# Moving loads, stores and steps in a four-layer kernel of cross attention and feed-forward experts

### What is the reference?

```python
x = x + _L0_xattn_ref(_layernorm(x), ctx, ctx, ...)   # 16 heads, causal
x = x + _L0_ffn_ref(_layernorm(x), ...)               # 8 experts, each takes its 512 best rows of 4096
x = x + _L1_xattn_ref(_layernorm(x), ctx, ctx, ...)   # 16 heads, masked; only the 32 best keys count
x = x + _L1_ffn_ref(_layernorm(x), ...)               # weights rounded to -1, 0, 1, rows to 8 bits
x = x + _L2_xattn_ref(_layernorm(x), ctx, ...)        # 16 heads
x = x + _L2_ffn_ref(_layernorm(x), ...)               # rows rounded to 8-bit floats, weight of 8 bits
x = x + _L3_xattn_ref(_layernorm(x), ctx, ctx, ...)   # one head, causal
x = x + _L3_ffn_ref(_layernorm(x), ...)               # 2 of 8 experts per row, and a shared one
```

### Which lines change?

- SP's loop over the early products of layer 1 now stands ahead of the four stores of x, `raw(0)`, the mask and layer 2's 8-bit weight.
- `load_cross` takes a part: Wk and Wv, counted by a semaphore of their own (`w1k`, `w2k`), then Wq, then Wo. Early products wait only for the first two. Layer 1's weights are still loaded at the same place, in this order. Of layer 2, Wk, Wv and Wq are loaded at the end of the second stage, after SP has waited for the last product of the last expert; only Wo is left to the third stage.
- POOL's first two scatters of an expert wait for DVE's first half alone.
- x's first piece is issued first in the third stage; pieces 2 and 3 get the times -1 and 8 in place of -12 and -11.
- All times in `TIMES` are new.

The diff; of `TIMES` the lines of ACT and some of PE and DVE are left out:

```diff
--- before.py
+++ after.py
@@ -324,7 +324,8 @@
         for h in range(1, 8, 2):
             sp.e.dma_start(self.BD[16 * h:16 * h + 16, 16 * h:16 * h + 16], c.a["L0_W1"]).then_inc(sig("a_w"), 16)
         walk(self.order, {"load_x": load_x, "fetch": fetch, "empty": empty, "ahead": lambda e: experts.load_expert(sp, e)})
-        load_cross(c, sp, 1)
+        for part in range(3):
+            load_cross(c, sp, 1, part)
         sp.wait_ge(sig("a_xs"), 16 * 12)
 
     def gpsimd(self, g):
@@ -642,18 +643,6 @@
         sp.wait_ge(sig("f_sct"), 16)
         sp.e.dma_start(self.S2, self.sc_d.rearrange("e (b j) -> (e b) j", b=16)).then_inc(sig("f_sct"), 16)
         sp.wait_ge(sig("f_sct"), 32)
-        for i in range(4):
-            sp.e.dma_start(self.acc_v[:, 8 * i:8 * i + 8, :], c.x[:, 8 * i:8 * i + 8, :]).then_inc(sig("f_acc"), 16)
-
-        def raw(i):
-            sp.wait_ge(sig("f_qd"), i)
-            src = a[("gT", "uT", "dT")[i]].rearrange("(k p) n -> p k n", p=128)
-            sp.e.dma_start(self.raw.rearrange("p (k n) -> p k n", k=src.shape[1]), src).then_inc(sig("f_qr"), 16)
-
-        raw(0)
-        sp.e.dma_start(self.mk[0:16, :], a["mask"]).then_inc(sig("f_mk"), 16)
-        sp.e.dma_start(self.w8.rearrange("p (k n) -> p k n", k=2),
-                       a["w8T"].bitcast(U8).rearrange("(k p) n -> p k n", p=128)).then_inc(sig("f_mk"), 16)
         for i, m in enumerate(EARLY1):
             sp.wait_ge(sig("f_kev"), i + 1)
             sp.e.dma_start(c.kv_d[0][i], self.KV[i % 4]).then_inc(sig(f"f_kes{i % 4}"), 16)
@@ -661,6 +650,18 @@
             if m // 8 not in [k // 8 for k in EARLY1[i + 1:]] and j < len(self.early_b):
                 sp.wait_ge(sig("f_kep"), i + 1)
                 context(j)
+        for i in range(4):
+            sp.e.dma_start(self.acc_v[:, 8 * i:8 * i + 8, :], c.x[:, 8 * i:8 * i + 8, :]).then_inc(sig("f_acc"), 16)
+
+        def raw(i):
+            sp.wait_ge(sig("f_qd"), i)
+            src = a[("gT", "uT", "dT")[i]].rearrange("(k p) n -> p k n", p=128)
+            sp.e.dma_start(self.raw.rearrange("p (k n) -> p k n", k=src.shape[1]), src).then_inc(sig("f_qr"), 16)
+
+        raw(0)
+        sp.e.dma_start(self.mk[0:16, :], a["mask"]).then_inc(sig("f_mk"), 16)
+        sp.e.dma_start(self.w8.rearrange("p (k n) -> p k n", k=2),
+                       a["w8T"].bitcast(U8).rearrange("(k p) n -> p k n", p=128)).then_inc(sig("f_mk"), 16)
         for e in range(2, 8):
             self.load_expert(sp, e)
             if e >= 6:
@@ -672,6 +673,9 @@
         sp.e.dma_start(c.mask_d, self.mq[0:16, :]).then_inc(sig("f_qw"), 16)
         sp.e.dma_start(c.tiny_d, self.mt[0:16, 2:3]).then_inc(sig("f_qw"), 16)
         sp.wait_ge(sig("f_qw"), 48)
+        sp.wait_ge(sig("f_dnp"), 16)
+        load_cross(c, sp, 2, 0)
+        load_cross(c, sp, 2, 1)
         for i in range(2):
             sp.wait_ge(sig(f"sa{i}"), 16 * 4 * 4)
 
@@ -709,12 +713,12 @@
 
         def scatter(e):
             ix = self.IX[e % 4][0]
-            g.wait_ge(sig("f_ys"), 2 * e + 2)
             if e == 0:
                 g.wait_ge(sig("f_acc"), 64)
             else:
                 g.wait_ge(sig(f"sa{(e - 1) % 2}"), 64 * ((e - 1) // 2 + 1))
             for i in range(4):
+                g.wait_ge(sig("f_ys"), 2 * e + 1 + i // 2)
                 g.e.indirect_dma_start(
                     out=self.acc_d, out_offset=bass.IndirectOffsetOnAxis(ap=ix[:, i:i + 1], axis=0),
                     in_=self.YS[e % 2][:, i, :], in_offset=None,
@@ -816,7 +820,7 @@
             made += 1
             j = self.early_b.index(m // 8)
             _, wk, wv, _ = cross_weights(c, 1)
-            p.wait_ge(c.sig("w1"), 64)
+            p.wait_ge(c.sig("w1k"), 32)
             p.wait_ge(sig(f"f_kc{j % 2}"), 16 * (j // 2 + 1))
             p.wait_ge(sig("f_xT"), B)
             p.wait_ge(sig("f_kev"), i - 2)
@@ -1152,15 +1156,18 @@
                 v.wait_ge(sig("f_qd"), e - 3)
 
 
-def load_cross(c, sp, layer):
+def load_cross(c, sp, layer, part):
+
 
     a = c.a
     if layer == 1:
         srcs = (a["L1_Wq"], a["L1_Wk"], a["L1_Wv"], a["L1_Wo"])
     else:
         srcs = (a["L2_Wq"], a["L2_Wkv"][:, 0:1024], a["L2_Wkv"][:, 1024:2048], a["L2_Wout"])
-    for dst, src in zip(cross_weights(c, layer), srcs):
-        sp.e.dma_start(dst, src.rearrange("(k p) n -> p k n", p=128)).then_inc(c.sig(f"w{layer}"), 16)
+    dsts = cross_weights(c, layer)
+    for i in ((1, 2), (0,), (3,))[part]:
+        sp.e.dma_start(dsts[i], srcs[i].rearrange("(k p) n -> p k n", p=128)
+                       ).then_inc(c.sig(f"w{layer}" + ("k" if part == 0 else "")), 16)
 
 
 def cross_weights(c, layer):
@@ -1606,7 +1613,8 @@
 
         def qk(b, g):
             bank, cx = enter((P, "qk", 8 * b + g)), self.CX[b % 2]
-            t.wait_ge(c.sig(f"w{self.layer}"), 64)
+            t.wait_ge(c.sig(f"w{self.layer}k"), 32)
+            t.wait_ge(c.sig(f"w{self.layer}"), 32)
             t.wait_ge(sig("xT"), b + 1)
             for cc in range(2):
                 i = mm(bank[:, 0:256], self.Wq[:, cc, 128 * g:128 * g + 128], self.XT[:, cc, :], start=(cc == 0),
@@ -2005,30 +2013,30 @@
 
 
 TIMES = {
-    "pe": {"late": -6, "c1.turn_x": -2.196, "c1.qk": -1.753, "c1.scores": -0.062, "c1.turn": 4.033,
-           "c1.values": 4.255, "c1.pv": 5.829, "c1.project": 6.925,
-           "c2.turn_x": -2.288, "c2.early": -1.593, "c2.qk": -1.478, "c2.scores": 0.013, "c2.values": 0.575,
-           "c2.turn": 2.923, "c2.pv": 4.729, "c2.project": 5.825,
...
-    "dve": {"late": 0, "c1.mask": -22, "c1.measure": -17.539, "c1.select": 0.954, "c1.best": 1.13,
-            "c1.weights": 3.189, "c1.add": 21.699,
-            "c2.scores": 0.044, "c2.inverse": 0.815, "c2.add": 20.677,
...
-    "pool": {"c1.measure": -17.065, "c1.norm": -4.102, "c1.remove": 2.438, "c1.blend": 2.999, "c1.add": 21.748,
-             "c2.norm": -4.333, "c2.turn_x": -0.566, "c2.scale": 1.477, "c2.add": 21.517,
-             "f1.norm": 23.92, "f1.down": 32.505,
-             "f2.norm": 23.106, "f2.out": 41.421},
-    "sp": {"weights": -14.632, "late": -6, "reload": 0, "c1.fetch": -9.736, "c1.load_k": 1.707, "c1.load_v": 5.74,
-           "c2.fetch": -3.975, "c2.load_k": -0.396, "c2.early_fetch": 0.4, "c2.early": 0.5, "c2.load_v": 4.252},
+    "pe": {"late": -6, "c1.turn_x": -3.107, "c1.qk": -1.643, "c1.scores": 0.089, "c1.turn": 4.286,
+           "c1.values": 4.352, "c1.pv": 5.872, "c1.project": 6.31,
+           "c2.turn_x": -2.542, "c2.qk": -1.458, "c2.early": -1.423, "c2.scores": 0.166, "c2.values": 0.695,
+           "c2.turn": 2.896, "c2.pv": 4.859, "c2.project": 6.078,
...
+    "dve": {"late": 0, "c1.mask": -22, "c1.measure": -17.059, "c1.select": 0.95, "c1.best": 1.054,
+            "c1.weights": 3.086, "c1.add": 21.196,
+            "c2.scores": 0.029, "c2.inverse": 0.959, "c2.add": 20.082,
...
+    "pool": {"c1.measure": -17.002, "c1.norm": -5.668, "c1.remove": 2.136, "c1.blend": 3.071, "c1.add": 21.738,
+             "c2.norm": -3.7, "c2.scale": 1.637, "c2.turn_x": 4.29, "c2.add": 20.901,
+             "f1.norm": 22.793, "f1.down": 33.044,
+             "f2.norm": 23.507, "f2.out": 40.133},
+    "sp": {"weights": -21.867, "late": -6, "reload": 0, "c1.fetch": -4.754, "c1.load_k": -1.072, "c1.load_v": 4.175,
+           "c2.early": -1.354, "c2.fetch": -1.2, "c2.load_k": -0.627, "c2.early_fetch": -0.546, "c2.load_v": 4.918},
 }
@@ -2046,7 +2054,7 @@
         self.f2 = Layer2FeedForward(c, w, rb)
         parts = (self.a1, self.f1, self.a2, self.f2)
         steps = {k: v for q in parts for k, v in q.steps().items()}
-        steps.update({"late": [((0,), 2)], "weights": [((0,), 0)], "reload": [((i,), t) for i, t in enumerate((-20, -13, -12, -11))]})
+        steps.update({"late": [((0,), 2)], "weights": [((0,), 0)], "reload": [((i,), t) for i, t in ((1, -13), (2, -1), (3, 8))]})
         self.order = {e: timetable(times, steps) for e, times in TIMES.items()}
         M = Banks(c.ps, (0, 1, 2, 3, 4, 5), [t for name, args in self.order["pe"] for q in parts
                                              for t in q.tenants(name, args)])
@@ -2065,9 +2073,10 @@
             c.late(sp, 2)
             self.a2.sync_small(sp)
 
+        reload(0)
         self.a1.sync_small(sp)
         self.f2.sync_begin(sp)
-        walk(self.order["sp"], {**self.a1.sync(sp), **self.a2.sync(sp), "reload": reload, "weights": lambda _: load_cross(c, sp, 2),
+        walk(self.order["sp"], {**self.a1.sync(sp), **self.a2.sync(sp), "reload": reload, "weights": lambda _: load_cross(c, sp, 2, 2),
                                 "late": late})
 
     def gpsimd(self, g):
```

More of the change, by code:

```diff
@@ L644, in sync @@
         sp.wait_ge(sig("f_sct"), 32)
+        for i, m in enumerate(EARLY1):
+            sp.wait_ge(sig("f_kev"), i + 1)
+            sp.e.dma_start(c.kv_d[0][i], self.KV[i % 4]).then_inc(sig(f"f_kes{i % 4}"), 16)
+            j = self.early_b.index(m // 8) + 2
```

(10 more changed lines are left out.)

### What did one profiled run look like?

How to read it: one execution, slowest core, us unless ns; L and a number is a source line. 1 busy time by engine, 2 the same in 40 slices (tenths; PEclk the granted TensorE clock), 3 DMA queues, 4 the chain that set the end, 5 groups by cost and what they waited for, 6 DMA issues and landing times.

```text
span 3398.1 us, 63456 instructions
## 1 busy us (share of the span) xinstructions
PE 3058.9 (90%) x19239; PEld 2162.9 (64%) x19271; DVE 2562.1 (75%) x9485; ACT 2341.5 (69%) x7209; POOL 2119.9 (62%) x3576
## 2 busy tenths in 40 slices
PE   8999977968978999999989999999999897997984
PEld 5666655536756776676666666666667554774873
DVE  5666645537999999999999999999999854552334
ACT  6777621106989999989989999989989873331111
POOL 5666502434877887888888888788788752015125
PEclk9999988988999999999999999999999998996997
DMA  3310152543100000000000000000000011002787
GB/s 126 110 62 29 53 186 80 135 119 122 54 26 1 4 11 12 4 12 12 4 21 12 6 12 17 15 6 11 8 19 11 25 44 47 22 15 98 237 261 250
DMA packets 145179, 195.60 MB, mean 58 GB/s; under 512 B 13219, under 2 KB 119228, under 8 KB 144700
## 3 DMA queue, kind: packets, MB, share of 16 engines
q1 hardware_dynamic: 132422, 166.35, 15.2%
q0 software_dynamic: 12288, 25.18, 2.8%
q10 hardware_dynamic: 128, 0.00, 0.0%
HBM read 127.38 MB, written 62.53 MB: 56 GB/s over the span
## 4 chain that ended last, share of the span: by engine, by line
DVE 30%; PE 24%; ACT 15%; POOL 7%; issue 7%; DMA 2%; another core or an unknown queue 1%; SPq 1%; POOLq 0%; ACTq 0%; DVEq 0%
DVE s_W L1446 5%; DVE s_W L1450 4%; DVE s_W L1432 3%; DVE s_W L1463 3%; DVE s_W L1428 2%; DVE s_W L1437 2%; PE ps L1672 2%; PE ps L1648 2%; ACT s_W L1564 2%; ACT s_W L1546 2%; POOL s_W L1369 2%; PE ps L2775 2%; PE ps L2764 2%; POOL s_W L228 2%; ACT s_W L1538 2%
## 5 line engine op out<-in xcount | busy, mean ns | idle before, releaser
L1369 POOL TENSOR_SCALAR s_W<-s_W 128x256 f32<-128x256 f32 x512 | 590.6, 1154 | 70.4 <-ACT s_W L1538 22.2
L1446 DVE MATCH_REPLACE8 s_W<-s_W 128x256 f32<-128x256 f32 x1024 | 410.0, 407 | 0.0
L1648 PE MATMUL ps<-s_W 64*128 64x256 f32 x2048 | 360.8, 428 | 37.2 <-ACT s_W L1511 19.3
L1373 POOL TENSOR_TENSOR s_W<-s_W 128x256 f32<-128x256 f32 x512 | 373.8, 751 | 20.5
L1450 DVE MAX8 s_W<-s_W 128x8 f32<-128x256 f32 x1024 | 379.6, 411 | 0.0
L1660 PE MATMUL ps<-s_idf,s_W 128*128 128x128 f32 x2048 | 329.5, 284 | 21.5 <-ACT s_W L1555 20.1
L1660 PEld LDWEIGHTS ps<-s_idf,s_W 128*128 128x128 f32 x2048 | 226.0, 141 | 164.4 <-issue 120.9
L1572 ACT ACTIVATE s_W<-ps 128x512 f32<-128x512 f32 x512 | 320.3, 626 | 4.7 <-PE ps L1660 2.6
L1564 ACT ACTIVATE s_W<-ps,s_W 128x256 f32<-128x256 f32 x512 | 242.3, 490 | 110.2 <-DVE s_W L1463 109.6
L1546 ACT ACTIVATE s_W<-s_W 128x256 f32<-128x256 f32 x512 | 263.9, 535 | 56.4 <-POOL s_W L1373 50.9
L363 POOL TENSOR_SCALAR s_W<-s_W 128x128 f32<-128x128 f32 (+1 forms) x512 | 210.0, 429 | 123.4 <-DVE s_W L400 122.1
(11 more groups left out here) (397 smaller groups left out, 7975.7 us busy)
## 6 DMA issues: line engine op xcount, KB each, us to landing
s_W<-in_ctxT SPq DMA_DIRECT2D x82, 256.0 KB, 2.8
s_RA<-in_L_expert SPq DMA_DIRECT2D x36, 514.0 KB
s_W<-keys_values SPq DMA_DIRECT2D x114, 128.0 KB, 2.1
s_RC<-in_L_expert SPq DMA_DIRECT2D x18, 514.0 KB
keys_values<-s_W SPq DMA_DIRECT2D x33, 256.0 KB, 2.0
s_RC<-expert_in SPq DMA_DIRECT2D x31, 256.0 KB
keys_values<-s_RC SPq DMA_DIRECT2D x24, 256.0 KB, 2.0
expert_in<-s_W SPq DMA_DIRECT2D x4, 1280.0 KB, 6.3
```

Of the source, the lines that this page charges most:

```text
L1369: at.append(g.did(g.e.tensor_scalar(cm[:, h, :], sc[:, h, :], sm[:, 48 + 8 * h + 7:48 + 8 * h + 8], NEG, ALU.is_lt, ALU.mult)))
L1373: g.e.tensor_tensor(cm[:, h, :], cm[:, h, :], sc[:, h, :], ALU.add).then_inc(sig("cut"), 1)
L1446: cut_at.append(v.did(v.e.match_replace(out=cut[:, h, :], in_to_replace=m8[rnd][h], in_values=cut[:, h, :], imm_value=-3e38)))
L1648: i = mm(out[:, h, 0:256], q[64 * h:64 * h + 64, :], k[64 * h:64 * h + 64, :], start=True, stop=not first)
```

### What were the times without the change?

| what | us |
|---|---|
| median of 3 runs | 3395.2 |
| lowest and highest run | 3391.97, 3395.51 |
| the profiled execution | 3399.79 |
| its span | 3398.1 |
| PE, DVE, ACT, POOL busy | 3058.9, 2562.1, 2341.5, 2119.9 |
| second, third and fourth stage begin on SP at about | 421, 750, 2860 |

### What was predicted before the run?

DVE, 96% busy in layers 1 and 2, bounds the kernel, with two real stalls ahead where PE awaits contexts. Gains of 14.85 - 1.0 + 16.1 + 4 = 34 us take the median from 3395.2 to 3361; range 3338 to 3382.

### Did it help?

Change in run time: -1.2%.

The changed kernel takes 3356.75 us (median of four runs, 3343.0 to 3361.76) against 3395.36 before: ratio 0.9882, interval 0.9852 to 0.9912. The forecast was 3361, with 3338 to 3382 as its range. The profiled execution took 3361.76 us (span 3359.9); 3365.8 had been forecast for it.

The account below looks back on a forecast made before the run.

Parts of the forecast that it names:

- Search: DVE's search: early contexts issued ahead of 5 MB, so the next round comes at 465.30 instead of 480.15; 14.85 us gained.
- Gathers: First expert's gathers, now among the moved 5 MB: 1.0 us lost, ends 0.1 and 5.7.
- collisions rival: Gathers 5.7 us late and the barrier 1.0 later instead of earlier: 27 us gained, 3368; chance 0.11.
- Barrier: End of the experts: scatters start earlier by halves, beside 3 MB of loads; SP passes 1.0 us earlier, ends 3.4 and -1.0.
- Start of layer 1: Third stage: PE's early product no longer waits for contexts and starts 16.1 us earlier, the barrier's 1.0 included.
- the cover: Start of layer 1: the early contexts' load costs nothing while PE's chain to 766.0 covers it, 4 us to spare.
- Order of steps: Layers 1 and 2, new times: 4 us gained out of 43 us of DVE's named waits; ends 43 gained or lost.
- a third of the 12.3: DVE's 12.3 us wait for the gate's activation, 1100 to 2650 us: a third taken as the 4 us gain.
- rival of a larger gain: Layers 1 and 2: the new order takes out half of the 43 us, 22 gained, 3343; chance 0.11.
- signs named for right: No early-product wait near 463, rounds 2.6 apart, x's stores 516 to 536, barrier near 735, scores 30 earlier, DVE 96%.
- those for wrong: Gathers landing with x's stores, ACT idle behind key stores in the first ten steps, DVE below 95% from 1100 to 2600.
- Two rivals: x's later pieces delay key stores, so ACT waits: 3374, chance 0.08; search stalls on a later context: 3376, chance 0.04.

Follow-up runs that it names:

- DVE's old `f1`: The changed kernel with DVE's six times of layer 1's feed-forward part (`f1`) set back to the old ones; ratio 0.9890.
- halves as before: The changed kernel with POOL's scatters waiting for both of DVE's halves, that wait ahead of the wait for earlier scatters; 3363.78 us, ratio 0.9893.
- both halves: The changed kernel with POOL's scatters waiting for both of DVE's halves, that wait put right ahead of the scatter; ratio 0.9897.
- new times alone: The kernel before the change with the whole new table of times and nothing else changed; ratio 0.9954.
- old times: The changed kernel with the whole old table of times, loads and stores where the change put them; ratio 0.9921.

### Why was the prediction right, and where its steps were not?

- **Search**: 14.85 forecast, 15.1 measured. Right, by the mechanism named.
- **Gathers**: forecast 1.0 lost, of ends 0.1 and 5.7. This step failed: 5.3 were lost, the end that I had put aside. I leaned to the row of the gather after a DMA share of 1.12, as the same transfer under load, and it was not under load: it began at 677.86, and the loads that SP had issued ahead of it had their last packet at 675.65. From 676 to 681 us only POOL's queue moves data in that trace, as the line below this list shows. Here 5 MB were still under way, so the row that was like it was the context behind 5 MB, 7.00 us. I had even worked out when these would be through, 536; they were at about 535, and the gathers came at 533. The collisions rival had nearly the right price, 5.7, though not for its reason: the gathers did not land with the last of the 5 MB.
- **Barrier**: forecast 1.0 earlier, of ends 3.4 and -1.0. It failed too, and outside its ends: -3.8. The split was worth 2.9 at the scatters, close to the 3.4 worked out, but the 3 MB cost 6.7. (The lower end should have been -1.2, twice 2.3 less 3.4; the measured time lies outside that too.) The scatters of expert 6 beside a store of weights, from which I took 2.3, had half as much beside them (3072 columns of 128 rows, 1.5 MB).
- **Start of layer 1**: 15.1 without the barrier forecast, 16.5 measured. x's first piece brings the key product 2.2 us forward, and the cover held: the context was there, no wait was left of 13.05.
- **Order of steps**: forecast 4, measured 11.7 in this profile and 16.5 on the mean. The step that failed is "a third of the 12.3": nearly all of that wait went, and 8 us of the wait for layer 2's scores, and the run with DVE's old `f1` speaks against the first as the row to price it from. The rival of a larger gain had 22.
- **Not counted**: the split by halves takes PE's waits for the rows of five experts away (3.8 us); the stalls of experts 5 and 6, behind the loads for rounding, took as much back. The 2.2 us ahead of S and the 1.5 of the last stage lie inside the spread of unchanged stretches.

The packets of the kernel before from 676 to 681 us, one packet of instructions left out, columns as above:

```profile
q0 software_dynamic: 335, 0.65, 50.9%
```

Of the signs named for right, the rounds, x's stores at 514.75 and DVE's share came; SP passed the barrier at 741.6 and not near 735, and the first scores came 25 us earlier and not 30. Of those for wrong one came in part: the gathers landed 3 us after the last packet of x's stores, held up by all that SP had issued ahead of them. Two rivals did not come: ACT waits for no store of keys from 765 to 900 us, and the rounds of the search stay 2.60 us apart to the last, at 496.57. The range held because it reached to both the collisions and the larger order gain, and they came together; nothing in the prediction said that they would cancel.

The sentence that I had taken from the Trainium skill, DMA: Bandwidth & Descriptors, section Queues, rings and completion order, on turns between queues, would have made the gathers 0.5 us slower; the trace, with 5.3, disagrees with that use of it. I had written that no run shows packets; the traces do list them by queue, and POOL's queue had none from 521 to 526, and then 24.0% of the engines beside 78.5%. What holds the first ones back, the trace does not show. The same section says further on that a semaphore's increment lands only after every earlier write of its DMA engine, across queues. This trace does not test that rule, since its packets are listed by queue and not by engine, and the 5.3 us do not need it: the gathers' own packets were late, the last of the first four at 532.35.

### What carries over to other kernels?

A small transfer on another queue still pays for the megabytes issued ahead of it: where a bulk load is moved, price each later transfer by what is still under way ahead of it, from the row in which a transfer stood behind the same amount, and look in that row whether the bulk was still running. Loads moved out of one wait landed in the next one here, so an order for all of them has to be written down: what is needed first goes first, small loads ahead of large ones. And where one engine is at 96%, small waits spread over two thousand microseconds were worth as much as the largest single stall, and the named waits did not tell which steps to move.

### What was not expected of the hardware?

- POOL's last scatters begin 0.27 us after DVE's scaling ends where the wait for it stands ahead of another wait, long fulfilled (737.59 after 736.44 + 0.88; with halves as before 732.98 after 731.83 + 0.88), and 0.74 us after it where it stands right ahead of the transfer (with both halves 735.99 after 734.37 + 0.88). The two runs differ in nothing else, and each expert took 0.7 us longer in the second.
- The new order brings a wait of its own. PE idles 1.48 us for ACT, and the granted clock falls behind it, from 1.00 to 0.57 of a 4 us stretch, most of it at the lower level of 1.2 GHz. The wait comes back in each round of some 123 us (16 slots), from 1100 to 2650 us twelve times, ten of them with the lower clock behind it. With the new times alone it is there too; in the kernel before and with the old times the granted clock stays at 1.00 over those 1550 us. Taking it away was not tried.

The two stretches in the changed kernel, columns as in rows 1, and the wait in PE's timeline:

```profile
1504.00:1508.00 4.00, 2.43 (x15) 1.21 (x14) 3.97 (x14) 3.99 (x11) 3.60 (x5) 1.00 0.10 33
1508.00:1512.00 4.00, 4.00 (x14) 3.34 (x14) 3.97 (x17) 3.09 (x11) 2.43 (x4) 0.57 0.02 4
```

```profile
1507.10 0.70 PE L1656 MATMUL ps<-s_W 64*128 64x256 f32 x4 [1.48 <-ACT s_W L1518]
```

- Profiled executions with the new table and no old time in it differ by up to 7 us in P, and the mean granted clock goes with it: at 0.960 and 0.961 P lay between 2027 and 2028, at 0.956 to 0.958 between 2028 and 2034.
